# Second layer of a two-layer gated cross-attention model: attention spread over half steps, feed-forward as units of 512 tokens

### Which function is being tuned?

```python
x = x + tanh(g_xattn[0]) * L0_xattn(layernorm(x), ctx, ctx, mask)     # 8 heads, 256x256 scores
x = x + tanh(g_ffn[0])   * L0_ffn(layernorm(x))                       # 8 experts, I = 512, top-p 0.9
h = layernorm(x)                                                      # layer 1 attention
scores = where(mask, h @ ctx.T / sqrt(256), -1e30)
x = x + tanh(g_xattn[1]) * valid * (softmax(scores) @ ctx)
h = layernorm(x)                                                      # layer 1 feed-forward
x4 = h.reshape(B, N // 4, 4, 256)
gate, up = split(einsum('bgeh,ehd->bged', x4, gate_up_proj))          # I = 256
x = x + tanh(g_ffn[1]) * einsum('bgei,eih->bgeh', silu(gate) * up, down_proj).reshape(B, N, 256)
```

### What does the change do?

The second layer's schedule is rewritten. Its attention takes one operation r per half step and one round per four half steps, starting at step 33 for rounds 0 to 6 and at half step 8 x 38 + 1 for round 7 (`late_base`). Its PE results go to `psT` (turned xn3), `ps1` (turned context, turned probabilities), `psV` (scores, readout) and `psM` (turned xn4), and the two norms have buffers and semaphores of their own. The feed-forward becomes 8 more units behind the 128 first-layer ones, two per group of two rounds (512 tokens): each takes 128 inner columns of all four experts, and uses `psG`, `psU`, `psY`, `unit_tanh`, `gate_mul`, `up_mul`, `unit_high` and `h_low` as the first-layer units do. One slot (`BUBBLE`) is left empty ahead of the last two. Second-layer context loads are issued in step 31 and weight loads from step 32; the high weight parts are cut by ACT, the low ones by DVE, in the last half steps of steps 33 to 36. The mask is one DVE operation instead of four, and masking with the row extreme is two instructions of the kind the first layer uses instead of three linked ones. Buffers are laid out in another order; the last step is 40 instead of 43.

```diff
+N_PAST = N_UNITS + 2 * (ROUNDS // 2)
+BUBBLE = N_PAST - 2
-LATE_START = 4 * ROUNDS + 3
-CUT_STEP = {TAIL_STEP + 1: {0: 0, 1: 1, 2: 2, 3: 3}}
+LAST_STEP = TAIL_STEP + 7
...
         def unit_at(n, hp, lag):
-            u = 4 * (n - FIRST) + hp - 1 - lag
-            return u if 0 <= u < N_UNITS else None
+            slot = 4 * (n - FIRST) + hp - 1 - lag
+            if slot == BUBBLE:
+                return None
+            u = slot if slot < BUBBLE else slot - 1
+            return u if 0 <= u < N_PAST else None
...
+        def late_base(t):
+            return 8 * TAIL_STEP + 4 * t if t < ROUNDS - 1 else 8 * (TAIL_STEP + 5) + 1
+        def late_at(n, i):
+            at = [(t, 8 * n + i - late_base(t)) for t in range(ROUNDS)]
+            return [(t, r) for t, r in at if -2 <= r <= 7]
...
 # SP
             def load_late_weights(e):
-                if e >= 2:
+                if e < 2:
+                    sp.wait_ge(s["pv_done"], 8 * B)
+                else:
                     sp.wait_ge(s["dw_split"], 4 * (e - 1))
...
-                if n == TAIL_STEP:
+                if n == TAIL_STEP - 2:
                     open_late()
-                    load_late_ctx(0)
-                    for e in range(3):
+                    for t in range(2):
+                        load_late_ctx(t)
+                if n == TAIL_STEP - 1:
+                    for e in range(2):
                         load_late_weights(e)
...
 # ACT, in each half step
+                        k = group_after(unit_at(n, hp, 3))
+                        if k is not None:
+                            late_y_out(k)          # psY -> d_yT, twice 128x512
...
+                    for t, r in late_at(n, i):
+                        if r == 0:   late_copy("xn3T", ...)        # psT -> x3T
+                        elif r == 1: late_copy("cxT", ...)         # ps1 -> ctxT
+                        elif r == 2: late_exps(t)                  # psV -> pc
+                        elif r == 3: late_copy("pT_ready", ...)    # ps1 -> pT
+                        elif r == 6: late_x_high(t)                # psM -> x4T, high part
+                    e = late_cut_at(n, i)
+                    if e is not None:
+                        late_w_high(e)
...
 # PE
+            def late_unit_in(u, bank, which, done):
+                k, ib = (u - N_UNITS) // 2, u % 2
+                i0 = which * NI1 + ib * P
+                for e in range(NE1):
+                    j = 0
+                    for kt in range(KT):
+                        for wp, xp in ((0, 0), (1, 0), (0, 1)):
+                            last = mm(bank[:, e * P:e * P + P], d_gu[:, wp, e, kt, i0:i0 + P], x4T[:, k, xp, kt, e, :],
+                                      start=(j == 0), stop=(j == 5))
+                            j += 1
+            def late_unit_down(u, hb):
+                k, ib = (u - N_UNITS) // 2, u % 2
...
+                for e in range(NE1):
+                    for i, (hpart, wp) in enumerate(((hp_hi, 0), (hp_hi, 1), (hp_lo, 0))):
+                        last = mm(psY[:, hb, e * P:e * P + P], d_dn[:, wp, e, ib, hb * P:hb * P + P],
+                                  hpart[:, u % 2, e * P:e * P + P], ...)
+            def late_read(t, r):
+                if r == 0:   ...; late_turn(psT, xn3, "xn3T")
+                elif r == 1: ...; late_turn(ps1, ctx2[:, t % 2, :, :], "cxT")
+                elif r == 2: ...; mm(psV[...], x3T[...], ctxT[...])          # scores, 4 matmuls
+                elif r == 3: pe.wait_ge(s["c_exp"], 2 * t + 2); pe.transpose(ps1[...], pc[...])
+                elif r == 4: pe.wait_ge(s["pT_done"], t + 1); mm(psV[...], pT[...], ctx2[...])
+                elif r == 6: ...; late_turn(psM, xn4, "xn4T")
...
                     if g + 1 < 8 * B:
                         scores(g + 1)
-                    if u2 is not None:
+                    for t, r in late_at(n, i):
+                        late_read(t, r)
+                    k = group_after(unit_at(n, hp, 3))
+                    if half == 1 and k is not None:
+                        late_y_turn(k)
+                    if u2 is not None and u2 < N_UNITS:
                         unit_down(u2, half)
+                    elif u2 is not None:
+                        late_unit_down(u2, half)
...
 # DVE
             def late_masked(t):
-                st.link(dve.scalar_tensor_tensor(out=sc, in0=psV, scalar=D ** -0.5, in1=mm, ...))
-                st.link(dve.tensor_tensor(sc, sc, neg, ALU.add))
-                dve.tensor_reduce(cmax, sc, AX.X, ALU.max, negate=True)
+                for u in range(2):
+                    at = psV[:, u * P:u * P + P]
+                    last = dve.tensor_tensor_reduce(out=at, in0=at, in1=neg[:, u, :], scale=-D ** -0.5, scalar=HIGH,
+                                                    op0=ALU.add, op1=ALU.min, accum_out=low[:, u:u + 1])
...
+                    for t, r in late_at(n, i):
+                        if r == -2:
+                            late_stats(t, 0)
+                            late_masks(t)
+                        elif r == -1: late_norm(t, 0)
+                        elif r == 2:  late_masked(t)
+                        elif r == 4:
+                            late_attend(t)
+                            late_stats(t, 1)
+                        elif r == 5:  late_norm(t, 1)
+                        elif r == 7:  late_x_low(t)
+                    e = late_cut_at(n, i)
...
+                    if e is not None:
+                        late_w_low(e)
```

More of the change, by code:

```diff
@@ L153, in eb @@
             return early.enter_context(nc.sbuf_tensor(name, shape, dt))
+        stage_t = eb("stage", [P, 3, 1024], F32)
+        q_stack = eb("q_stack", [P, 2, 2, 2, 4, D], BF16)
+        k_stack = eb("k_stack", [P, 2, 2, 4, D], BF16)
+        p32 = eb("p32", [P, 2, 2, 256], F32)
+        p_parts = eb("p_parts", [P, 4, 2, 2, 256], F16)
+        p_turn = eb("p_turn", [P, 4, 2, 2, 2, P], F16)
+        mask_in = eb("mask_in", [P, 2, 2, 256], F32)
+        v_parts = eb("v_parts", [P, 2, 2, 2 * H, VC], BF16)
+        parts = eb("parts", [P, 2, 3, D], BF16)
+        qk32 = eb("qk32", [P, 2, D], F32)
+        rem = eb("rem", [P, 2, D], F32)
+        ctx_in = eb("ctx_in", [P, 2, D], F32)
         w_bd = eb("w_bd", [P, 3, P], F32)
@@ L196, in lb @@
             return late.enter_context(nc.sbuf_tensor(name, shape, dt))
+        ctx2 = lb("ctx2", [P, 2, 2, D], F32)
+        m_u8 = lb("m_u8", [P, NPAIR, P], U8)
+        ctxT = lb("ctxT", [P, 2, KT, P], F32)
+        x3T = lb("x3T", [P, 2, KT, P], F32)
+        xn3 = lb("xn3", [P, 2, D], F32)
         d_gu = lb("d_gu", [P, 2, NE1, KT, 2 * NI1], F16)
@@ L218, in build @@
         cr = lb("cr", [P, 2], F32)
-        x4T = lb("x4T", [P, 2, KT, NE1, 64], F16)
         dy_gate = lb("dy_gate", [P, 1], F32)
[L221 to L225, removed]
+        d_yT = d_st[:, 0, 0:1024].rearrange("p (h t) -> p h t", h=2)
+        xo = d_st[:, 1, 0:1024].rearrange("p (r n) -> p r n", r=2)
         late.close()
@@ L307, in load_stacks @@
                              src[1][0]).then_inc(s[f"stack{par}_loaded"], 16)
-        steps = range(LATE_START + ROUNDS + 1)
+        steps = range(LAST_STEP + 1)
         @block.sync
@@ L356, in open_late @@
             def open_late():
[L359 to L364, removed]
+                sp.wait_ge(s["wgrp_T"], W_PIECES)
                 sp.dma_start(m_u8[:, :, :],
@@ L404, in step @@
                         load_weight_stage(6 + g // 2)
-                if n == TAIL_STEP:
+                    for t, r in late_at(n, i):
+                        if r == 5 and t + 2 < ROUNDS:
+                            load_late_ctx(t + 2)
+                    out_group = group_after(unit_at(n, i // 2, 4))
+                    if i % 2 == 0 and out_group is not None:
+                        for tt in range(2):
+                            store_out(2 * out_group + tt)
+                    if (n, i) in ((TAIL_STEP + 1, 0), (TAIL_STEP + 2, 0)):
+                        load_late_weights(n - TAIL_STEP + 1)
+                if n == TAIL_STEP - 2:
                     open_late()
-                    load_late_ctx(0)
-                    for e in range(3):
+                    for t in range(2):
+                        load_late_ctx(t)
+                if n == TAIL_STEP - 1:
+                    for e in range(2):
                         load_late_weights(e)
[L410 to L417, removed]
             load_small_weight(0, "wst_loaded")
@@ L441, in _ @@
                 step(n)
-            sp.wait_ge(s["out_stored"], 16 * ROUNDS)
+            for tt in range(2):
+                sp.wait_ge(s[f"out{tt}_stored"], 16 * (ROUNDS // 2))
         @block.gpsimd
@@ L552, in step @@
                         pow2(tail)
[L553 to L563, removed]
+                    u1 = unit_at(n, hp, 1)
+                    if half == 1 and u1 is not None:
+                        h_low(u1)
+                    for t, r in late_at(n, i):
```

(203 more changed lines are left out.)

288 lines of the change are left out of this document (71 added, 217 removed).

### What did one profiled run look like?

The page is one execution under the profiler, slowest core; times in us unless marked ns, Lnnn a source line. Parts: engine busy times, 40 slices in busy tenths (PEclk is TensorE's granted clock), DMA queues, the critical chain, the costliest instruction groups (busy, mean ns, idle before and its releaser), DMA issues.

```text
span 1012.2 us, 24981 instructions
## 1 busy us (share of the span) xinstructions
PE 815.8 (81%) x9015; PEld 700.1 (69%) x9015; DVE 779.4 (77%) x2496; ACT 580.8 (57%) x1258; POOL 566.8 (56%) x565
## 2 busy tenths in 40 slices
PE   2445656889999999989999899999999688865564
PEld 2334444778888887878878788887788577754553
DVE  4385778898988989889898889989895686655652
ACT  2265777767777776676767577776673132222222
POOL 3253646777787776868777687877563122221110
PEclk9555676999999999999999999999999799987787
DMA  3759999786777887687877867678760400000100
GB/s 126 212 115 222 228 222 198 150 143 127 142 138 140 154 155 142 128 131 147 144 150 145 142 120 147 145 134 144 121 111 12 131 26 12 22 22 22 43 12 21
DMA packets 319520, 122.67 MB, mean 121 GB/s; under 512 B 274716, under 2 KB 312612, under 8 KB 319396
## 3 DMA queue, kind: packets, MB, share of 16 engines
q1 hardware_dynamic: 318656, 120.53, 59.6%
q10 hardware_dynamic: 740, 0.54, 0.2%
HBM read 45.53 MB, written 8.39 MB: 53 GB/s over the span
## 4 chain that ended last, share of the span: by engine, by line
PE 45%; DVE 20%; DMA 12%; issue 10%; ACT 5%; POOL 4%; SPq 3%; POOLq 0%; DVEq 0%; ACTq 0%
PE psU L754 11%; PE psG L754 10%; PE psY L754 8%; DMA p_turn<-p_parts 7%; PE psV L754 4%; PE ps L754 4%; DVE ps L1098 3%; PE psT L754 2%; DVE th_ga_h L1193 2%; PE psM L754 2%; POOL p_parts L530 2%; DMA stage<-in_L_ffn_up_w 2%; DMA stage<-in_L_ffn_gate_w 2%; PE psV L911 2%; DVE psT L1098 1%
## 5 line engine op out<-in xcount | busy, mean ns | idle before, releaser
L530 POOL TENSOR_TENSOR p_parts<-p,p_parts 128x512 f16<-128x512 f32 x256 | 297.6, 1165 | 169.3 <-ACT p_parts L636 155.6
L522 POOL TENSOR_TENSOR hp_lo<-th_ga_h,hp_hi 128x512 f16<-128x512 f32 x128 | 149.3, 1166 | 121.5 <-ACT hp_hi L660 119.0
L754 PE MATMUL psU<-xT,w_gu 128*128 128x256 f16 x1536 | 190.2, 274 | 30.7 <-DVE th_ga_h L1193 29.7
L754 PE MATMUL psG<-xT,w_gu 128*128 128x256 f16 x1536 | 194.4, 278 | 1.3 <-DVE th_ga_h L1185 1.3
L754 PE MATMUL psY<-w_dn,hp_hi 128*128 128x256 f16 x1024 | 183.8, 275 | 1.1 <-POOL hp_lo L522 1.1
L754 PEld LDWEIGHTS psU<-xT,w_gu 128*128 128x128 f16 x1536 | 142.4, 98 | 53.6 <-DVE th_ga_h L1193 37.5
L636 ACT ACTIVATE p_parts<-p 128x512 f16<-128x512 f32 x256 | 161.3, 630 | 27.6 <-DMA p_turn<-p_parts 26.3
L754 PEld LDWEIGHTS psG<-xT,w_gu 128*128 128x128 f16 x1536 | 146.3, 99 | 21.0 <-DVE th_ga_h L1185 1.4
L628 ACT ACTIVATE p<-psT,exp_bias 128x256 f32<-128x256 f32 x256 | 107.8, 475 | 71.2 <-DVE exp_bias L1102 55.7
L754 PE MATMUL psY<-w_dn,hp_lo 128*128 128x256 f16 x512 | 140.4, 274 | 0.0
L628 ACT ACTIVATE p<-ps,exp_bias 128x256 f32<-128x256 f32 x256 | 107.7, 475 | 57.0 <-DVE exp_bias L1102 55.2
(11 more groups left out here) (164 smaller groups left out, 1171.9 us busy)
## 6 DMA issues: line engine op xcount, KB each, us to landing
mask_in<-in_mask_Bx2048x_ff SPq DMA_DIRECT2D x32, 256.0 KB, 3.1
part_scratch<-parts SPq DMA_DIRECT2D x16, 384.0 KB, 3.2
q_stack<-part_scratch SPq DMA_DIRECT2D x62, 96.0 KB
k_stack<-part_scratch SPq DMA_DIRECT2D x62, 96.0 KB
stage<-in_L_ffn_gate_w SPq DMA_DIRECT2D x8, 512.0 KB, 5.0
stage<-in_L_ffn_up_w SPq DMA_DIRECT2D x8, 512.0 KB, 4.8
stage<-in_L_ffn_down_w SPq DMA_DIRECT2D x8, 512.0 KB, 4.5
p_turn<-p_parts SPq DMA_TRANSPOSE x256, 3.5
```

What stands on the lines that cost most here:

```text
L522: pool.tensor_tensor(hp_lo[:, u % 2, :], hb32[:, u % 2, :], hp_hi[:, u % 2, :], ALU.subtract).then_inc(s["h_split"], 1)
L530: pool.tensor_tensor(p_parts[:, g % 4, 1, :, :], p32[:, g % 2, :, :], p_parts[:, g % 4, 0, :, :], ALU.subtract).then_inc(s["plo_done"], 1)
L754: return pe.matmul(out_, lhsT, rhs, start=start, stop=stop, skip_group_check=shares_bank)
```

### How fast was the old version?

| | |
|---|---|
| time, median of 3 runs | 1007.66 us (1003.5 to 1012.44) |
| profiled execution: its own time | 1013.97 us |
| profiled execution: its span | 1012.2 us |
| mean granted TensorE clock | 0.905 |
| PE busy | 815.8 us (81%) |
| PEld busy | 700.1 us (69%) |
| DVE busy | 779.4 us (77%) |
| ACT busy | 580.8 us (57%) |
| POOL busy | 566.8 us (56%) |

### What was predicted before the run?

Behind 757 us PE limits lone units and serial waits limit lone second-layer rounds; attention beside units removes those waits. 757 + 98 + 10 + 29 + 38 + 9 + 14 = 955 us, 80% range 932 to 984.

### What happened to the run time?

Faster: a run takes 7.6% less time than it did.

| | before | after |
|---|---|---|
| time, median | 1010.05 us (4 runs) | 932.52 us (4 runs, 929.68 to 937.34) |
| ratio | 1 | 0.9238, 95% interval 0.9203 to 0.9274 |
| profiled execution, time / span | 1013.97 / 1012.2 us | 937.34 / 935.6 us |
| mean granted clock | 0.905 | 0.942 |
| PE busy | 815.8 us (81%) | 792.4 us (85%) |

The account below looks back on a forecast made before the run.

Parts of the forecast that it names:

- 6.47 us weight load: Behind about 757 us, in the kernel before: the load of weights is on the chain too, at 6.47 us.
- The lone rounds' serial chain: Second-layer rounds running alone, each operation waiting for another engine: some 119 us, about six rounds of 19.95 us, goes.
- Fourteen unit slots with seven rounds in them: Rounds 0 to 6 beside units: PE 12.6 us, DVE about 12.4, in-order waits make 14 per two slots, 98 us.
- weight cuts and routing: Added to the rounds beside units: weight cuts and the last routing add 10 us.
- the unit slots around them: Four slots before and three after the slots carrying rounds 0 to 6: 7 x 4.2 = 29 us.
- six wide units with the last round beside them: Wide units 1 to 6, behind the first-layer units, with the last round beside them: 38 us.
- the last two units and the drain: End of the kernel: last two wide units 9 us, drain through down, evacuation, turn and store 14 us.
- The clock rises with the denser PE: Second-layer stage, at clock 0.81 where rounds run alone: clock rises with the denser PE; no size given.
- The way to slower: Rounds beside units: each half step pays a PE round trip, two slots 22 us, total about 1015 us; slower: 0.03.

### Why was the prediction right, and what made it 22 us too slow?

**Main cause.** The kernel went from 1010.05 to 932.52 us (ratio 0.9238) chiefly because the second layer's attention now runs beside first-layer units that keep TensorE busy through the attention's waits. With the new order kept but rounds 0 to 6 moved behind those units, the kernel took 984.27 us (ratio 0.9724): 52 of the 78 us are gone again. Per round: a round standing alone took 11.3 us on average in that kernel; beside units a round and its two units took 13.3 us, of which 2 x 4.15 us are the units' own, so the round, weight cuts included, adds 5.0 us. Seven rounds at 6.3 us of difference make 44 us, and the profiled executions of the two kernels, 981.2 and 935.6 us, lie 45.6 us apart; the medians spread a little further.

**What the remaining 26 us are.** Loading the second layer's data early, with two of the four weight cuts put a step earlier, brought 8 us in the kernel before (1003.78 us, ratio 0.9918): the prediction had named the 6.47 us weight load on the chain. The other 18 or so belong to the new order within the attention (two rounds in flight, no shared bank and buffer), to the 512-token feed-forward units and to the cuts shared with ACT, together; they were not separated. A hint of size: a lone round took 19.1 us before, feed-forward included; with the new order it takes 11.3 us without it, and the eight wide units come to 4 us each.

**The lone rounds' serial chain vanishes from the end.** Right. The prediction said that six rounds, in which each operation waits for another engine, would go. No such stage is left in the changed kernel. The 19.95 us that it gave for one of them, from the turn of xn3 at 906.66 us to that at 926.61 us, is the longest of four such intervals. The next turns in the kernel before start as follows, and the mean of the four is 19.1 us:

```profile
945.26 0.49 PE psV L911 x4
...
964.49 0.49 PE psV L911 x4
...
982.98 0.48 PE psV L911 x4
```

**Fourteen unit slots with seven rounds in them, at 14 us for two slots.** This is the term that was mis-sized. The prediction took 12.6 us of PE and an estimated 12.4 us of DVE for a round beside two units, made it 14 for in-order waits, and added 10 us for weight cuts and routing: 108 us in all, or 15.4 a round. Measured were 12.48 us without a cut, 14.2 to 14.8 with one and 13.3 on average, so 93 us for seven. Two pieces were too high. PE was busy 11.72 us in a round without a cut, not 12.6; with 8.3 us of it for the units, the attention has 3.4 us and not 4.3. It had been priced partly from rows of the stage at clock 0.81, where the scores took 1.17 us; at clock 1.00 they took 0.91 us. And the waits beyond the fuller engine, which in such a round is PE (DVE was busy 11.18 us), were 0.8 us and not 1.4. A weight cut then cost 1.74 us, which is what it added to DVE's busy time (12.91 against 11.18 us).

That last number shows DVE's strict order at work: the cut stands in it ahead of a multiply that frees a bank for PE, and the round grows by the cut's whole time. The Trainium skill, "TensorE: Matmul & The Clock Gate", section "Architectural detail: the array is 16× 32×32, not 1× 128×128", says that ACT and DVE take their instructions strictly first in, first out; this trace agrees, as the multiply that frees the up bank comes in the chain only after 1.13 and 0.60 us of weight cut, and PE waited 0.73 us for it. With 1.44 us of statistics and a trip to GpSimd left out of each round the kernel took 919.89 us, and PE's share from 785 to 860 us rose from 88% to 94%. How much of that is DVE's work, how much the trip, and how much a stall of 0.83 us in the second norm that goes with them (told at the end) was not separated.

**The other terms.** From 757 us to the first wide unit's gate the prediction had 137 us, measured were 125.7 (882.69 us). As the rounds account for 93 of these, the unit slots around them, with the fourth weight cut, took 33 us and not 29, which offsets a part of the error. For six wide units with the last round beside them it had 38 us, measured 35.2 (to 917.88 us). For the last two units and the drain it had 9 + 14 = 23 us, measured 17.7 (to 935.6 us). The three differences, 11.3 + 2.8 + 5.3 us, make up the distance from 955 us to the span of 935.6 us. They all point the same way. That the median still lies in the stated range, by half a microsecond, owes something to luck; the direction and its cause do not.

**The clock rises with the denser PE.** It did: the rounds run at clock 1.00 beside units, where the kernel before had 0.81 in 935 to 960 us. Its share is a part, not the main cause. In the kernel with lone rounds the clock was 0.62 over 843 to 930 us; with matmuls put into PE's waits it was 1.00 in 835 to 910 us, a round took 10.06 instead of 11.3 us, and the kernel 974.88 instead of 984.27 us. By the medians that is 9 us, by the ratios to the kernel before 7. So of the 52 us some 7 to 9 are clock and some 43 or more are waits without company. The Trainium skill, "TensorE: Matmul & The Clock Gate", section "What's actually happening", says that the throttled state is the default and that activity releases it; these two runs agree.

**The way to slower** was that every half step pays a round trip between engines, because late operations on DVE and ACT wait for PE ahead of the multiply that frees the next bank; two slots would then take 22 us. Only a small part of it came about. From 780 to 880 us PE waited for those multiplies 8.3 us in all, in 15 waits of at most 1.0 us, and for the turns of xn4 0.28 us each, but for the first (1.26 us). The turn of the probabilities, for which PE waited 1.54 us when the rounds stood alone, follows without a wait here, since a unit's up block and half of its down block stand between it and the scores.

### What carries over to other kernels?

A chain of small dependent operations cost least beside work that is throughput-bound: here a round cost 19.1 us alone before (with its feed-forward), 11.3 us alone in a better order, and 5.0 us beside units. Deal out one operation per slot, long enough ahead of its use that the filler work covers the hand-over, and then count the in-order engine that serves both streams; here that was DVE at 90%, and 1.4 us off it in each round, with a trip to GpSimd, was worth 13 us. Price the matmuls of the new stage at the clock they will have there, not at that of the sparse stage they come from.

### What did the hardware show that was not expected?

Much more busy time raised the clock only a little in one kernel and fully in the other. In the kernel before, matmuls of 128x512 put into its lone rounds raised PE's busy time in 935 to 960 us from 13.50 to 19.20 of 25 us, and the clock stayed at 0.80; over the last 119 us it went from 0.78 to 0.85. In the kernel with the new order and lone rounds, the same kind of filler raised it from 15.23 to 18.66 of 25 us in 860 to 885 us, and the clock from 0.64 to 1.00. The two kernels differ in the other matmuls that PE runs in a round and in how these are spaced; which of that makes the difference was not tried.

A norm on DVE took twice its time beside a GpSimd operation. In the changed kernel the two `tensor_scalar` operations of 128x256 that write a round's second norm take 1.56 us together in six of seven rounds, and 0.73 us in the remaining one. Those of the first norm take 0.73 us. Each time it was 1.56 us, GpSimd had begun a subtraction of 128x512 (1.16 us) 0.07 us before the first of the two: at 820.48 and 820.55 us in one round. The power, for which DVE waits, stands just ahead of that subtraction on GpSimd. In the kernel with lone rounds, where no such subtraction runs beside them, all 28 take 0.40 to 0.42 us each. So some 0.83 of the 11.18 us for which DVE counts as busy in a round look like waiting, and they lie on the chain ahead of the turn of xn4. Moving the subtraction away from the norm, everything else the same, was not tried.
